# Attention in bands of 512 queries with VectorE adding the probabilities, and its rows kept in SBUF

**Profile.** How to read it: one execution, slowest core, us unless ns; L and a number is a source line. 1 busy time by engine, 2 the same in 40 slices (tenths; PEclk the granted TensorE clock), 3 DMA queues, 4 the chain that set the end, 5 groups by cost and what they waited for, 6 DMA issues and landing times. The chain is left out here.

```text
span 4903.4 us, 60599 instructions; the slowest of 8 cores (4864.9 to 4903.4 us)
## 1 busy us (share of the span) xinstructions
PE 4424.3 (90%) x20992; PEld 2000.5 (41%) x20992; DVE 2648.3 (54%) x3451; ACT 1348.8 (28%) x1653; POOL 120.1 (2%) x230
## 2 busy tenths in 40 slices
PE   5998999977888888839879999999999997999996
PEld 2443444333333333314334444444444443444443
DVE  4555877861111111104466666666666665666867
ACT  0000000005666666622233333333323230000002
POOL 0000000000000000000000000000000000000000
PEclk9999999988999999969989999999999998999998
DMA  9668445535666666662345555555555535343536
GB/s 189 155 167 213 117 134 134 161 97 117 143 140 142 141 143 144 144 146 99 121 86 76 88 78 84 81 81 81 82 84 82 85 55 170 152 156 142 195 148 230
DMA packets 329076, 622.95 MB, mean 127 GB/s; under 512 B 111440, under 2 KB 252240, under 8 KB 295248
## 3 DMA queue, kind: packets, MB, share of 16 engines
q1 hardware_dynamic: 298288, 412.19, 30.9%
q0 software_dynamic: 30496, 206.88, 23.4%
HBM read 525.99 MB, written 222.30 MB: 153 GB/s over the span
## 5 line engine op out<-in xcount | busy, mean ns | idle before, releaser
L1234 PE MATMUL pd<-wdb,hb 128*128 128x512 bf16 x3584 | 775.8, 380 | 33.3 <-DMA hb<-h_sp 29.5
L617 ACT ACTIVATE ptq<-sps 128x1024 bf16<-128x1024 f32 (+7 forms) x768 | 588.7, 773 | 301.5 <-PE sps L557 222.5
L317 PE MATMUL psA<-wform,xform 128*128 128x512 bf16 x2560 | 577.5, 384 | 75.6 <-DVE wform L344 43.6
L1234 PEld LDWEIGHTS pd<-wdb,hb 128*128 128x128 bf16 x3584 | 350.9, 98 | 458.1 <-issue 37.0
L576 PE MATMUL smtp<-ptq,allones 128*128 128x512 bf16 (+3 forms) x1280 | 375.0, 359 | 140.1 <-ACT ptq L617 133.1
L646 DVE TENSOR_TENSOR avout<-avp,sums_sb 128x1024 bf16<-128x1024 f32 x32 | 39.2, 1224 | 851.7 <-ACT sums_sb L626 851.7
L1254 DVE TENSOR_TENSOR acc<-acc,pd 128x1024 f32<-128x1024 f32 x296 | 352.3, 1217 | 180.1 <-PE pd L1234 179.8
L317 PE MATMUL psB<-wform,xform 128*128 128x512 bf16 x1920 | 430.6, 381 | 10.8 <-DMA wform<-wqkv 5.0
L557 PE MATMUL sps<-Qh,Kh 128*128 128x512 bf16 (+3 forms) x1280 | 384.0, 359 | 49.5 <-DMA v<-v_sp 49.5
L317 PEld LDWEIGHTS psA<-wform,xform 128*128 128x128 bf16 x2560 | 251.6, 99 | 389.5 <-issue 98.5
L581 PE MATMUL avp<-ptq,v 128*128 128x512 bf16 (+3 forms) x1280 | 371.6, 356 | 0.2 <-DVE avout L646 0.2
(11 more groups left out here) (117 smaller groups left out, 4512.6 us busy)
## 6 DMA issues: line engine op xcount, KB each, us to landing
wd_sp<-dwf SPq DMA_DIRECT2D x32, 1792.0 KB, 9.7
h_sp<-hst SPq DMA_DIRECT2D x64, 896.0 KB, 8.4
wdb<-wd_sp SPq DMA_DIRECT2D x28, 2048.0 KB, 7.9
hb<-h_sp SPq DMA_DIRECT2D x56, 1024.0 KB, 9.7
xform<-xf_sp POOLq DMA_DIRECT2D x12, 3584.0 KB, 16.5
dwf<-dwq POOLq DMA_DIRECT2D x32, 1024.0 KB, 8.4
wf<-gwq POOLq DMA_DIRECT2D x32, 1024.0 KB, 10.1
wf<-uwq POOLq DMA_DIRECT2D x32, 1024.0 KB, 10.0
```

The costliest lines, as they stand in the source:

```text
L317: mm = E.matmul(dst[:, i, :], xform[xb][:, xs, kt, i * 128:(i + 1) * 128], wform[c][:, ws, kt, :], start=(new and kt == 0), stop=(kt == 7) ...
L617: E.activation(ptq[s % 3][:, c0:1024], sps[s % 2][:, c0:1024], AF.Exp, bias=0.0, scale=QK_SCALE).then_inc(prob, 1)
L1234: mm = E.matmul(pd[w % 4][:, c:c + 512], hb[v % 3][:, kt, t * 128:(t + 1) * 128], wdb[u % 2][:, kt, c:c + 512], start=(kt == 0), stop=(kt ...
```

**Old kernel.**

| what | value |
|---|---|
| time, median of 2 runs | 4945.0 us (4897.55 and 4992.45) |
| profiled execution, its own time | 4904.97 us |
| its span, slowest core | 4903.4 us (cores 4864.9 to 4903.4) |
| PE busy | 4424.3 us (90%) |
| DVE busy | 2648.3 us (54%) |
| ACT busy | 1348.8 us (28%) |
| mean granted TensorE clock of the cores | 0.962 to 0.966 |

**Computes.**

```python
# 4 sequences x 4096 tokens x 2048 channels, 16 heads of 128
q, k = rope(q), rope(k)
att = einsum('bhtd,bhsd->bhts', q, k) * scale
att = where(causal, -inf, att)
att_prob = softmax(att, axis=-1)
att_v = einsum('bhts,bhsd->bhtd', att_prob, v)
att_v = transpose(att_v, (0, 2, 1, 3)).reshape(B, T, C)
x = layernorm(x + att_v @ w_out.T + b_out)
```

**Change tried.** Attention works in four bands of 512 queries per head. A step takes two key blocks, `jj` and `16 + jj`, into the two halves of one score buffer, with one exponential over both; there are 640 steps in place of 768 and five buffers of probabilities. The values of step s-2 are multiplied after the scores of step s. VectorE adds the two halves of a step's probabilities, then those of two steps, and TensorE multiplies only this sum with the matrix of ones. The sums and the values have two PSUM buffers each; the closing matmuls with zeros are gone. The preparation of down weights is cut into 192 pieces between the additions. All tiles from here on lie at fixed SBUF addresses: the scaled rows are written to `rows_sb`, which stays; the output weights are loaded during attention. In the output projection GpSimd adds the bias to the residual input, VectorE adds the product, and a DMA transpose writes y over the rows. The first two gate/up weights are loaded in the output projection, and the first operands of the down product at the end of the gate/up stage.

```diff
 # attention, TensorE
+for s in range(NS + 4):
+    if s < NS:
+        scores(s)
+    if 2 <= s < NS + 2:
+        values(s - 2)
+    if s >= 4 and s % 2 == 0:
+        sums((s - 4) // 2)
...
-for ca, cb in segs:
-    E.matmul(smtp[:, ca:cb], allones[:], ptq[rb][:, ca:cb],
-             start=(t == 0), stop=False)
...
+def sums(p):
+    h, band, jj, c0 = steps[2 * p]
+    b = 4 * h + band
+    if jj == 0 and b >= 2:
+        E.wait_ge(recip, b - 1)
+    E.wait_ge(quad, p + 1)
+    E.matmul(smp[b % 2][:, c0:512], allones[:], qs[p % 2][:, c0:512],
+             start=(jj == 0), stop=True,
+             skip_group_check=True).then_inc(smm, 1)
 # attention, ScalarE
-            E.activation(ptq[s % 3][:, c0:1024], sps[s % 2][:, c0:1024],
-                         AF.Exp, bias=0.0, scale=QK_SCALE).then_inc(prob, 1)
+            if s >= 5:
+                E.wait_ge(pv, s - 4)
+                E.wait_ge(padd, s - 4)
+            E.activation(pt[s % 5][:, :, c0:512], sps[s % 2][:, :, c0:512],
+                         AF.Exp, bias=0.0, scale=QK_SCALE).then_inc(prob, 1)
 # attention, VectorE
+def pair_sum(s, dst, c0):
+    E.wait_ge(prob, s + 1)
+    E.tensor_add(dst[:, c0:512], pt[s % 5][:, 0, c0:512],
+                 pt[s % 5][:, 1, c0:512]).then_inc(padd, 1)
+for p in range(NS // 2):
...
+    if p >= 2:
+        E.wait_ge(smm, p - 1)
+    pair_sum(s, qs[p % 2], ca)
...
+    pair_sum(s + 1, qb, cb)
+    while done[0] < 192 and done[0] * 8 <= 3 * (s + 2):
+        weight_piece(done[0])
+        done[0] += 1
+    E.wait_ge(padd, s + 2)
+    E.tensor_add(qs[p % 2][:, cb:512], qs[p % 2][:, cb:512],
+                 qb[:, cb:512]).then_inc(quad, 1)
 # attention to output projection
-E.dma_start(out=av_sp[h, :, band * 1024:(band + 1) * 1024],
-            in_=avout[band][:]).then_inc(av_out[band], 16)
+E.tensor_mul(rows_sb[:, h, band * 512:(band + 1) * 512],
+             avp[b % 2][:], inv[b % 2][:]).then_inc(scaled, 1)
...
-E.dma_start(out=avs[:, d, :],
-            in_=av_sp[d, :, (tb // 4) * 512:(tb // 4 + 1) * 512]
-            ).then_inc(av_in, 16)
 # output projection
+    E.tensor_add(xot[tb % 3][:], xot[tb % 3][:], bo_bc[:]).then_inc(xb, 1)   # GpSimd
...
-    tr = E.transpose(ttp[fg][:, f8 * 128:(f8 + 1) * 128],
-                     y1nst[tb % 2][:, f * 128:(f + 1) * 128],
-                     ident[:])
...
+    E.dma_start_transpose(out=rows_sb[:, :, tb * 128:(tb + 1) * 128],
+                          in_=y1nst[tb % 2][:]).then_inc(y_t[tb % 2], 16)
 # gate/up stage, last portion
+    E.dma_start(out=hb[0][:], in_=h_sp[0, 0, 0].rearrange(
+        "p (k c) -> p k c", k=8)).then_inc(h_in[0], 16)
...
+    E.dma_start(out=wdb[0][:], in_=wd_sp[5, 0].rearrange(
+        "p (k c) -> p k c", k=8)).then_inc(wd_in[0], 16)
```

More of the change, by code:

```diff
@@ L25 @@
 QK_SCALE = 1.0 / math.sqrt(D)
+MAP0 = 18688
 def build_program():
@@ L445, in build_program, with at @@
     phase_project()
-    def phase_attn():
+    def at(name, offset, shape, dtype):
+        return nc.alloc_sbuf_tensor_at(name, shape, dtype, offset=MAP0 + offset)
+    rows_sb = at("rows_sb", 57344, [128, 16, NTOK], BF16)
+    woT = at("woT", 143872, [128, 16, C], BF16)
+    wf = [at(f"wf{i}", o, [128, 7, 1024], BF16)
+          for i, o in enumerate((122880, 0, 14336, 28672))]
+    wo_in = [sem(f"wo_in{i}") for i in range(16)]
+    def phase_attn():
+        Kh = [at(f"Kh{i}", 8192 * i, [128, T], BF16) for i in range(2)]
+        Qh = [at(f"Qh{i}", 16384 + 4096 * i, [128, NTOK], BF16) for i in range(2)]
+        v2 = [at(f"v2_{i}", 24576 + 16384 * i, [128, 32, 256], BF16) for i in range(2)]
+        pt = [at(f"pt{i}", 122880 + 2048 * i, [128, 2, 512], BF16) for i in range(5)]
+        qs = [at(f"qs{i}", 133120 + 1024 * i, [128, 512], BF16) for i in range(2)]
+        qb = at("qb", 135168, [128, 512], BF16)
+        inv = [at(f"inv{i}", 136192 + 2048 * i, [128, 512], F32) for i in range(2)]
+        masksT = at("masksT", 140288, [128, 2, 128], BF16)
+        dwf = [at(f"dwf{i}", 180736 + 14336 * i, [128, 7, 1024], BF16) for i in range(2)]
@@ L448, in phase_attn @@
         es = ExitStack()
         with es:
[L450 to L461, removed]
+            sps = [ps(es, f"sps{i}", [128, 2, 512], F32) for i in range(2)]
+            avp = [ps(es, f"avp{i}", [128, 512], F32) for i in range(2)]
+            smp = [ps(es, f"smp{i}", [128, 512], F32) for i in range(2)]
@@ L470, in phase_attn @@
             prob = sem("prob")
-            wsum = sem("wsum")
-            band_mm = sem("band_mm")
+            pv = sem("pv")
+            padd = sem("padd")
+            quad = sem("quad")
+            smm = sem("smm")
             logsum = sem("logsum")
@@ L475, in phase_attn, with band_of @@
             scaled = sem("scaled")
[L476 to L485, removed]
+            NS = 640
+            steps = []
+            first = []
+            for h in range(H):
+                for band in range(4):
+                    first.append(len(steps))
+                    for jj in range(4 * band + 4):
+                        steps.append((h, band, jj, max(0, jj - 4 * band) * 128))
+            first.append(NS)
+            def band_of(s):
+                h, band, jj, c0 = steps[s]
+                return 4 * h + band
             def pool(E):
-                E.dma_start(out=masksT[:], in_=masksT_in).then_inc(mk_in, 16)
+                E.dma_start(out=masksT[:], in_=masksT_in.rearrange("p (u q) -> p u q", u=2)
+                            ).then_inc(mk_in, 16)
                 for a in range(32):
@@ L494, in pool @@
                                 ).then_inc(dw_in[a % 2], 16)
+                    if 4 <= a < 22 and a % 2 == 0:
+                        d = (a - 4) // 2
+                        E.dma_start(out=woT[:, d, :], in_=woT_in[d * 128:(d + 1) * 128, :]
+                                    ).then_inc(wo_in[d], 16)
+                E.wait_ge(dw_out[0], 256)
+                E.wait_ge(dw_out[1], 256)
+                for d in range(9, 16):
+                    E.dma_start(out=woT[:, d, :], in_=woT_in[d * 128:(d + 1) * 128, :]
+                                ).then_inc(wo_in[d], 16)
@@ new lines, in kq_load, with v_load @@
+                    E.dma_start_transpose(out=Kh[h % 2][:, None, :], in_=kf[:, hc]
+                                          ).then_inc(kq_in[h % 2], 16)
+                    E.dma_start_transpose(out=Qh[h % 2][:, None, :], in_=qf[:, hc]
+                                          ).then_inc(kq_in[h % 2], 16)
+                def v_load(v):
+                    if v >= 2:
+                        E.wait_ge(pv, 80 * (v - 1))
+                    E.dma_start(out=v2[v % 2][:],
+                                in_=v_sp.rearrange("b p d -> p b d")
+                                [:, :, v * 256:(v + 1) * 256]).then_inc(v_in[v % 2], 16)
@@ L520, in wd_store @@
                                 in_=dwf[a % 2][:]).then_inc(dw_out[a % 2], 16)
[L522 to L526, removed]
-                    E.dma_start(out=av_sp[h, :, band * 1024:(band + 1) * 1024],
-                                in_=avout[band][:]).then_inc(av_out[band], 16)
[L530 to L540, removed]
+                events = [(40 * (h - 1) if h >= 2 else h, 0, h) for h in range(H)]
+                events += [(80 * (v - 1) + 2 if v >= 2 else v + 0.5, 1, v)
+                           for v in range(8)]
+                events += [(16 * a + 17, 2, a) for a in range(32)]
+                for when, kind, i in sorted(events):
+                    (kq_load, v_load, wd_store)[kind](i)
                 E.wait_ge(dw_out[0], 256)
@@ L544, in tensor, with scores @@
             def tensor(E):
-                def scores(h, band, t):
-                    s = first_step(h, band) + t
-                    hb, pb, qb = h % 2, s % 2, band * 1024
+                def scores(s):
+                    h, band, jj, c0 = steps[s]
+                    hb, pb = h % 2, s % 2
+                    if jj == 0 and band == 0:
+                        E.wait_ge(kq_in[hb], 32 * (h // 2 + 1))
                     if s >= 2:
                         E.wait_ge(prob, s - 1)
[L550 to L564, removed]
-                    mm.then_inc(score, 1)
@@ L585, in tensor @@
-                E.wait_ge(mk_in, 16)
[L586 to L601, removed]
-                        E.matmul(smtp[:, 512:1024], allzeros[:], ptq[rb][:, 512:1024],
-                                 start=False, stop=True).then_inc(band_mm, 1)
@@ new lines, in scores @@
+                    for u in range(2):
+                        key0 = (16 * u + jj) * 128
+                        mm = E.matmul(sps[pb][:, u, c0:512], Kh[hb][:, key0:key0 + 128],
+                                      Qh[hb][:, band * 512 + c0:(band + 1) * 512],
+                                      start=True, stop=not diag)
+                        if diag:
+                            mm = E.matmul(sps[pb][:, u, c0:c0 + 128], ident[:],
```

(142 more changed lines are left out.)

254 lines of the change are left out of this document (71 added, 183 removed).

**After the run.** The edit saved 5.8% of the run time.

The changed kernel is faster: the ratio to the kernel before is 0.942, with a 95% interval of 0.9375 to 0.9467. Executions in which one die ran at a lower clock are left out on both sides; what remains is 4618 to 4634 us, against 4895 to 4899 us before. The profiled execution took 4627.76 us, its span on the slowest core, core 3, is 4626.2 us. The forecast was 4480 us, with a range of 4420 to 4570.

The account below looks back on a forecast made before the run. ScalarE was to become attention's limit. Savings of 300 us in attention, 72 in the gap, 42 after it and some 20 by preload sum to 434 from 4905, or 4471; with clock and contention 4480 us, range 4420 to 4570.

Parts of the forecast that it names:

- The gap between attention and output projection: Between attention and output projection: 79 us, spent on loading, shrink to some 7, 72 saved.
- The output projection's product: In the output projection: 1024 matmuls take 221 us at 216 ns each.
- the stretch up to the next stage: The 267 us after the gap: reloads of rows and the transposes go, 42 us saved.
- The preload ahead of the down product: Ahead of the down product: the preload takes some 20 of the 29.5 us.
- VectorE's work in attention: In attention: added additions, some 360 us, beside its 169 make 530 us, with waits 600.
- ScalarE's at 650: In attention: as many elements exponentiated in fewer instructions, sums inverted in more, about 650 us.
- with ScalarE as the limit attention takes 700 us: In attention: ScalarE limits, it and TensorE disturb each other a little; 700 us from 1000, 300 saved.
- The limit itself: In attention: ScalarE becomes the limit, a full step costing it 1.02 us against TensorE's 0.97.
- The rival of the prediction: Attention's chain exponential, additions, sum, `qs` reuse not hidden, and SBUF transposes stalling the projection: about 5020 us; chance slower 0.02.
- Its threshold: In attention: the rival's sign, a double step taking over 1.7 us.
- The weight pieces: In attention: long weight pieces standing ahead of a sum disturb the engines a little.

**Why the prediction was wrong.**

The kernel became faster by 277 us, not by 434. The main cause of the gain is the one that was named: the softmax sums left TensorE (4474 matmuls in attention before, 3392 after; attention 122 us shorter), and the rows left DRAM (the gap behind attention 73 us shorter). That is read from the two traces; no run put one of these back alone. The main cause of the miss is one wait. VectorE stands still for 191 us in attention, in front of pieces of down weights whose load has not landed, and the additions of probabilities stand behind these pieces in its program. Attention less this wait is 686 to 698 us on the eight cores, against the 700 forecast, so the wait accounts for the whole miss.

**What was right.** The gap between attention and output projection was forecast to shrink by 72 us, and did by 73. The output projection's product was to take 221 us and took 223, at a granted clock of 0.99. With GpSimd adding the bias and the DMA transposing y both hidden, as forecast, the stretch up to the next stage fell by 59 us, forecast 42. The preload ahead of the down product brought 15.5 us, forecast 20. VectorE's work in attention was put at 530 us and is 498, ScalarE's at 650 and is 612.

**The step that failed.** It was the sentence that with ScalarE as the limit attention takes 700 us, 300 saved. Attention took 882 us and saved 122. TensorE, ScalarE and VectorE were each summed, DMA was not, and the weight pieces were allowed for by their length, with nothing for the wait for their load, which measured 170 to 204 us. The stage moves about 140 MB whatever its length: 135 GB/s before, over 1000 us, and 200 at 700 us. Moreover, the down weights are prepared in the first 512 of 640 steps, so most of the bytes were asked for in a shorter time still.

**The limit itself was right.** With four down-weight buffers, output weights loaded later and the weight pieces spread over all 640 steps, three of eight cores took 670 us of attention without any wait for a load, with ScalarE busy for 609 of them. In the changed kernel, the last 133 us of attention, after the last weight piece, have ScalarE busy for 122. It is what keeps attention from this limit that was missed.

**What makes the load late.** Three things. The runs show that each is there; they do not divide the 191 us among them.

- The round trip. The down weights come in 32 portions, and there are two buffers. Each portion is loaded, worked on in six pieces over 14 steps, stored, and only then is the buffer free. With K and Q loaded by transpose for two heads only, the DMA engines are at 0.73 and VectorE still waits 87 to 114 us, attention takes 773 to 798 us. Four buffers on top of that, with the output weights loaded later, leave 4 to 64 us of waiting and 673 to 739 us of attention.
- The company in the queues. Stores rose from 9.6 to 13.6 us, loads from 8.3 to 10.4, K loads from 8.3 to 11.3 us at the median. Moving only the 8.4 MB of output weights out of attention took about 15 us off the wait.
- The place of the store in SyncE's program. SyncE also issues the transposed loads, and while it does, a finished portion waits for its store: 12 of 32 stores went out 3.5 to 24 us late, 98 to 138 us in all on a core. With the transposed loads of 14 heads left out, no store was late, and the wait fell by some 90 us; that holds the shorter transfers too (stores 15.1 to 13.5 us, loads 11.0 to 10.1, in the mean). With the loads kept and the pace of the pieces cut to 20 steps per portion, 14 of 32 stores were still 6 to 11 us late and VectorE still waited 103 to 134 us. No run gave the stores to another engine.

VectorE executes in program order, so one late operand holds everything behind it: an addition whose operands were ready at 1313 us ran at 1331. That agrees with the Trainium skill, "DVE: scalar operands, raw-bit mode, write accounting and state across instructions", section "Flops that outlive an instruction", which calls VectorE's queue one in-order queue. Loads and stores are issued by different engines here and yet slow each other. That agrees with "Issuing engines are not separate DMA queues" in the Trainium skill's "DMA: Bandwidth & Descriptors", by which they interleave on the same 16 engines.

**The rival of the prediction** was the chain of exponential, two additions, sum and reuse of the sum's buffer. It is not what costs: without late loads, a core with the whole of this chain runs at the ScalarE limit, 670 us. Its threshold, 1.7 us for two steps, was no sign of a slower kernel either: at ScalarE's 1.02 us per step two steps take 2.04, and the kernel before took 3.1 for the same work (1000 us over 320). The weight pieces were named as a small disturbance for their length, 1.2 us at most. Their length is harmless; their wait is up to 25 us.

**The granted clock** fell from 0.96 to 0.89 in attention. That follows the stops: it was 0.86 while weights were prepared and 1.00 after the last piece. TensorE's busy time was 637 us, against 604 on the core that ran at 0.99, so it was not the limit in either.

**What stays open.** Four buffers with all loads kept made attention 1100 to 1225 us, with K loads of 39 to 68 us at the median. That the transposed loads are needed for this is shown, since without them it is gone. In the traces such a K load takes 84 to 93 us at the median when it is issued with two down-weight stores in flight, and 8 to 11 with none. With the pieces spread over all steps, the three cores that escaped had no K load behind two stores, the other five had 15. No run set this order on purpose, so it is a reading and not a test, and why those three never came into it stays open. Nor is it shown how much of the 191 us each cause would carry with the other left in place: four buffers, which allow the round trip more time, brought on the slow transposed loads and with them late stores.

**What to carry to other kernels.**

When a stage gets shorter, sum its bytes over the new length, beside the engines' work: here DMA went from a share of 0.59 to 0.90 while no engine was near its limit. A side task placed in the program order of an engine that has become part of the main loop must never wait; place its first instruction so late that its load has surely landed, and spread it over the whole stage. The pace alone, 20 steps per portion in place of 16, took 74 us off attention in the mean of the cores, of which some 40 reached the kernel's time (4583 and 4591 us). Read the program of the engine that issues the transfers too: a store that frees a buffer should not stand behind loads whose issue takes long. Here that is argued from the trace and was not tried.

**What the runs showed of the hardware.**

- More transfers in flight can move fewer bytes. With transposed loads of K and Q (most of their packets under 512 bytes) among the stores, one core's DMA fell from 188 GB/s in one stretch to 88 and 101 GB/s in others, at a higher busy share, and one K load of 1 MB took 90 us. The same load took 8.3 us in the kernel before.
- Issuing a transposed K load held SyncE for 5.2 to 5.8 us (median of a core) in the kernel before, and for 38 to 58 us with four buffers. What stands behind it in SyncE's program waits that long.
- Cores that run the same program fared differently in one execution: 670 to 913 us for the same attention.
- A DMA transpose of y from SBUF to SBUF (128 by 2048, bfloat16) landed after 3.8 us at the median, sooner than the 5.2 us of a Q load of the same size from DRAM before.
- GpSimd's addition of 128 by 2048 float32 values took 4.52 us and was hidden in 13.9 us per block.
